# Alternating score tiles and an earlier exponential in the second half of a self-attention

## What was changed

The scores of pairs 5 to 7 go alternately to `st[1]` and `st[0]`; a pair's scores wait for the shift of the pair that last used the same tile. The first attention output moves one pair later and, with the first mixture input, from `st[1]` to `st[0]`. ScalarE takes pair 4's exponential ahead of the loop and, in the loop, the exponential of pair j + 1 ahead of the copies of pair j. VectorE's order is as it was.

```diff
+        def score_tile(j):
+            return st[j % 2 if j > HP else 0]
...
             def self_scores(j):
...
-                wait(pe, sig["fsub"], j)
+                wait(pe, sig["fsub"], j if j <= HP else j - 1)
+                if j == HP + 1:
+                    pe.wait_ge(sig["fv"], 4)
...
-                        last = mm(st[0][64 * a:64 * a + SP, g, 0:GB * S], fq_t[r, 2 * j + a, :], k_blk[r, 2 * j + a, :])
+                        last = mm(score_tile(j)[64 * a:64 * a + SP, g, 0:GB * S], fq_t[r, 2 * j + a, :], k_blk[r, 2 * j + a, :])
...
             def attention_output(c):
                 pe.wait_ge(sig["fo"], HP * (c + 1))
-                pe.wait_ge(*((sig["fv"], 4), (sig["fpt"], 2 * NP))[c])
+                pe.wait_ge(*((sig["fsub"], NP - 1), (sig["fpt"], 2 * NP))[c])
...
-                if j == HP + 1:
+                if j == NP - 2:
                     attention_output(0)
...
             def score_max(j):
-                dv.tensor_reduce(s_max[j % 2][:, :, :], scores_of(st[0]), AX, ALU.max).then_inc(sig["fmax"], 1)
+                dv.tensor_reduce(s_max[j % 2][:, :, :], scores_of(score_tile(j)), AX, ALU.max).then_inc(sig["fmax"], 1)
...
+            self_exp(HP)
             for j in range(HP, NP):
-                self_exp(j)
+                if j + 1 < NP:
+                    self_exp(j + 1)
                 take_probs(j)
                 take_output(j - 1)
                 round_weights(j - 2)
```

More of the change, by code:

```diff
@@ L794, in attention_output @@
                 pe.wait_ge(sig["fo"], HP * (c + 1))
-                pe.wait_ge(*((sig["fv"], 4), (sig["fpt"], 2 * NP))[c])
+                pe.wait_ge(*((sig["fsub"], NP - 1), (sig["fpt"], 2 * NP))[c])
                 for j in half_pairs[c]:
-                    last = mm((st[1][0:PT, 0, :], mx[1])[c][0:PT, (j % HP) * D:(j % HP + 1) * D],
+                    last = mm((st[0][0:PT, 0, :], mx[1])[c][0:PT, (j % HP) * D:(j % HP + 1) * D],
                               fo_t[:, j * PT:(j + 1) * PT], fwo_t)
@@ L804, in mixture_input @@
                     pe.wait_ge(sig["gates"], 1)
-                normed_transposes(c, (st[1][:, 1, :], mx[0][:, :])[c], sig["r2_ps"])
+                normed_transposes(c, (st[0][:, 1, :], mx[0][:, :])[c], sig["r2_ps"])
             def gate_logits(c):
@@ L1100, in score_shift @@
                 wait(dv, sig["fexp"], j - 1)
-                dv.tensor_tensor(s_rel[j % 2][:, :, :].rearrange("p (g h) k -> p g h k", g=2), scores_of(st[0]),
+                dv.tensor_tensor(s_rel[j % 2][:, :, :].rearrange("p (g h) k -> p g h k", g=2), scores_of(score_tile(j)),
                                  bc(s_max[j % 2][:, :, :], [128, 2, GB, S], 3), ALU.subtract).then_inc(sig["fsub"], 1)
@@ L1205, in add_attention @@
                 step(dv.tensor_tensor(xn3[:, p, :], xn3[:, p, :],
-                                      (st[1][0:PT, 0, :], mx[1][0:PT, :])[c].rearrange("p (j d) -> p j d", d=D), ALU.add))
+                                      (st[0][0:PT, 0, :], mx[1][0:PT, :])[c].rearrange("p (j d) -> p j d", d=D), ALU.add))
                 sum_squares(c, c + 3)
@@ L1474, in mixture_take @@
                 ac.wait_ge(sig["r2_ps"], c + 1)
-                ac.activation(r2_t[:, halves[c]], (st[1][:, 1, 0:HALF], mx[0][:, 0:HALF])[c], ACT.Copy, scale=ln2) \
+                ac.activation(r2_t[:, halves[c]], (st[0][:, 1, 0:HALF], mx[0][:, 0:HALF])[c], ACT.Copy, scale=ln2) \
                     .then_inc(sig["r2"], 1)
```

## The computation

```python
q = (x @ wq.T).reshape(B, S, num_heads, D)      # 16 heads of 8
k = (x @ wk.T).reshape(B, S, num_heads, D)
v = (x @ wv.T).reshape(B, S, num_heads, D)
scores = jnp.einsum('bqhd,bkhd->bhqk', q, k) * scale
probs = jax.nn.softmax(scores, axis=-1)
out = jnp.einsum('bhqk,bkhd->bqhd', probs, v).reshape(B, S, H)
h = x + out @ wo.T
h = h + _moe(_rmsnorm(h, ln2_w), ...)           # top 2 of 8 experts
```

## Where the time went without the edit

| what | value |
|---|---|
| median of three runs | 616.16 us (615.74 to 620.0) |
| the profiled execution: its time, its span | 622.82 us, 620.9 us |
| busy share of the span: PE, DVE, ACT, POOL | 92%, 61%, 54%, 37% |
| chain that ended last, by engine | PE 84%, DVE 7%, ACT 4% |
| self-attention of pairs 4 to 7 | about 517 to 537 us of the span |
| granted clock of TensorE, 520 to 525 us and 525 to 535 us | 0.66 and 1.00 |

### One profiled run, no edit

One profiled execution on the slowest core, in us unless ns is written; L12 is line 12 of the kernel. 1 busy time (PEld: TensorE's weight loads), 2 busy tenths in 40 slices (PEclk: granted clock), 3 DMA queues, 4 the chain that ended last, 5 costly groups with the idle time before them and its releaser, 6 DMA issues.

```text
span 620.9 us, 15971 instructions
## 1 busy us (share of the span) xinstructions
PE 572.2 (92%) x6090; PEld 442.3 (71%) x6090; DVE 377.7 (61%) x769; ACT 332.3 (54%) x459; POOL 227.3 (37%) x189
## 2 busy tenths in 40 slices
PE   1999768899999999999999999999998898699996
PEld 1557723687777787787787787787786574589996
DVE  4651257557666667667667667667745467666664
ACT  1321334476666676676676666666655255536321
POOL 2550059536336336336336336336122105500000
PEclk9999958799999999999999999999998758989999
DMA  8234107026736736736636736735700030000001
GB/s 277 96 75 87 50 2 149 4 85 134 170 98 133 163 91 142 165 90 141 162 95 139 168 92 136 168 95 119 150 2 2 14 124 2 1 1 2 1 0 31
DMA packets 19933, 56.69 MB, mean 91 GB/s; under 512 B 4534, under 2 KB 12855, under 8 KB 19636
## 3 DMA queue, kind: packets, MB, share of 16 engines
q1 hardware_dynamic: 19892, 56.15, 38.3%
HBM read 18.81 MB, written 0.46 MB: 31 GB/s over the span
## 4 chain that ended last, share of the span: by engine, by line
PE 84%; DVE 7%; ACT 4%; DMA 2%; issue 2%; SPq 1%; DVEq 0%; ACTq 0%
PE st L451 27%; PE mx L451 19%; PE ms L451 18%; PE pv L451 18%; DVE part_max L1009 3%; DMA ctx<-in_ctx_t 2%; PE mx L769 1%; ACT q_stack L1306 1%; DVE xn L898 1%; DVE s_max L1095 1%; DVE ffn L1144 0%; DVE x_sb L992 0%; ACT w_hi L1471 0%; PE st L735 0%; DVE s_rel L1101 0%
## 5 line engine op out<-in xcount | busy, mean ns | idle before, releaser
L1009 DVE TENSOR_REDUCE part_max<-mx 128x1 f32<-128x500 f32 x329 | 219.8, 677 | 124.7 <-PE mx L451 124.7
L1311 ACT ACTIVATE p<-st 125x896 f32<-125x896 f32 x192 | 176.0, 917 | 93.2 <-PE st L451 87.6
L451 PE MATMUL mx<-k_hi,q_blk 128*128 128x500 f32 x329 | 158.8, 492 | 3.0 <-DVE part_max L1009 0.7
L451 PEld LDWEIGHTS st<-q_stack,k_stack 97*125 97x125 f32 x768 | 112.4, 191 | 19.1 <-issue 12.1
L451 PE MATMUL st<-q_stack,k_stack 97*125 97x224 f32 x768 | 119.5, 278 | 0.6 <-ACT q_stack L1306 0.6
L451 PE MATMUL pv<-p,v 125*32 125x112 f32 x3072 | 94.7, 263 | 1.4 <-ACT p L1311 1.4
L1562 POOL TENSOR_TENSOR k_hi<-k_f,ones 128x500 fp32r<-128x500 f32 x48 | 49.0, 1020 | 102.8 <-ACT k_f L1295 63.0
L451 PEld LDWEIGHTS mx<-k_hi,q_blk 128*128 128x128 f32 x329 | 62.4, 193 | 33.8 <-DVE part_max L1009 28.7
L451 PEld LDWEIGHTS pv<-p,v 125*32 125x32 f32 x3072 | 70.9, 110 | 20.5 <-issue 14.4
L1565 POOL TENSOR_TENSOR k_lo<-k_f,k_hi 128x500 fp32r<-128x500 f32 x48 | 60.2, 1255 | 3.8
L1596 POOL TENSOR_TENSOR u_col<-u_mask 128x112 f32<-128x112 f32 x16 | 6.7, 419 | 137.5 <-DVE u_mask L1048 133.0
(11 more groups left out here) (210 smaller groups left out, 650.6 us busy)
## 6 DMA issues: line engine op xcount, KB each, us to landing
k_stack<-k_hi SPq DMA_DIRECT2D x128, 187.5 KB, 4.7
ctx<-in_ctx_t SPq DMA_DIRECT2D x48, 250.0 KB, 2.7
k_stack<-k_lo SPq DMA_DIRECT2D x64, 187.5 KB, 4.8
w<-in_w SPq DMA_DIRECT2D x1, 2048.0 KB, 7.9
fw<-in_fw SPq DMA_DIRECT2D x1, 1029.0 KB, 11.8
conv_sb<-in_conv_w SPq DMA_DIRECT2D x1, 768.0 KB
xw<-in_xw SPq DMA_DIRECT2D x1, 516.0 KB, 10.7
mw<-in_mw SPq DMA_DIRECT2D x1, 450.5 KB, 9.1
```

The lines of the kernel that those rows point to most:

```text
L451: return pe.matmul(o, lhs, rhs, start=start, stop=stop, skip_group_check=True)
L1009: dv.tensor_reduce(part, scores, AX, ALU.max).then_inc(mx_read, 1)
L1311: ac.activation(split(p_sb[s % PB][:, :]), st[s % 2][0:CK, :, 0:HALF], ACT.Exp) \
```

## Expected

The prediction took a dependency cycle through VectorE, ScalarE and TensorE as the bound: from pair 4's shift to pair 7's last copy, terms summed to 22 to 23.3 us against 15.3, 6.7 to 8 us lost, giving 624 us, from 620.5 to 627.5.

## Timing with the edit

Slower: a run takes 1.8% more time than it did.

| kernel | time | ratio to before |
|---|---|---|
| before, in the runs of this comparison | 617.56 us median (615.74 to 620.0) | |
| after | 629.21 us median (627.22 to 629.5) | 1.0179, 95% interval 1.0132 to 1.0226 |

The change costs 11 to 12 us. The two profiled executions differ by less, 620.9 and 627.6 us of span, because the one of before spent 4.5 us more ahead of the change: its pair 4 scores start at 517.42 us, those of after at 512.88 us. From there to the end 103.5 us pass before and 114.7 after, 11.2 us more.

A forecast was written before the change was run, and what follows sets the result against it.

The forecast's parts named there:

- The direction and the loop: Pairs 4 to 7: overlapping steps become one loop over three engines, 6.7 to 8 us lost; slower by over 1% 0.78.
- The strongest other way: Pairs 4 to 7: value products finish early enough that divides never hold VectorE, only the head start remains; 615 us.
- What edge closes the loop: On VectorE, the next maximum and shift stand behind the divide, which waits for the value product; 6.9 us to shift 6.
- divide and mask: On VectorE between the value product and pair 6's maximum: divide 0.62 us, mask 1.14 us.
- TensorE's terms: TensorE's pieces in the sum: value product rest 0.77 us, scores 1.0 to 1.8, attention output and half the transposes 1.7 to 2.3.
- the rest of a value product: On TensorE behind the copies and ahead of the divide: 0.77 us.
- the attention output with half of pair 7's transposes: On TensorE, ahead of pair 7's last copies: 1.7 to 2.3 us, an estimate from the eight-matmul product.
- the first key mask: On VectorE between shift 4 and shift 5, ahead of pair 5's maximum: 1.14 us.
- TensorE's wait of 2.43 us: Ahead of pair 5's scores: the change frees this wait and pulls that pair's maximum about 1.3 us ahead.
- about 3 us of idling a turn: TensorE idles about 3 us in each loop, so the upper half of the 6.7 to 8 us loss is likelier.

## Review

### Why the kernel became slower, and where the prediction held and failed

The main cause is ScalarE's order. In the new order it takes the exponential of pair j + 1 ahead of the copies of pair j, while the other engines still put pair j's value product and divide ahead of the next maximum. Shift, exponential, copies, value product, next scores or divide, maximum and shift then follow one another. With ScalarE's order alone put back, the kernel took 1.0007 of the time before (0.9975 to 1.0038). With that order alone put into the kernel before, it took 1.0154 (1.0119 to 1.0188). With the order kept, but scores issued earlier on TensorE and divides later on VectorE, it took 1.0018 (0.9992 to 1.0044). The tiles and the moved attention output don't explain the loss: both were in the kernel that took 1.0007.

**The direction and the loop were right.** The prediction named this loop: each exponential behind the shift, the copies behind the exponential, the value product behind the copies, the divide behind the product, and the next maximum and shift behind the divide. Before the change VectorE was held 0.9 us in all, between pair 4's shift and pair 7's last copy, by reciprocals waiting for value products; after it, 10.9 us. Waits of that stretch, first of before, then of after (engine and line, waited for: total us, times, longest):

```profile
DVE r_den L1109 <- PE pv L451: 0.9, 2, 0.7
```

```profile
DVE r_den L1115 <- PE pv L455: 10.9, 3, 3.7
```

The strongest other way, that the divides never hold VectorE and only the head start of pair 5's scores remains, is refuted by the same line. The Trainium skill states in "TensorE: Matmul & The Clock Gate", section "Architectural detail: the array is 16× 32×32, not 1× 128×128", that ScalarE's and VectorE's queues are strictly first in, first out. The trace agrees: VectorE sat up to 3.7 us ahead of one divide with nothing taken past it.

**What edge closes the loop was half right.** The prediction put pair 6's maximum behind pair 4's divide and the key mask. In the trace of after it waited 0.61 us longer, for the scores, which stand behind the value product on TensorE and took 1.77 us at the slow clock. With 17 matmuls that nobody reads put into TensorE's waits, which took 1.0102 of the time before (1.0056 to 1.0148), the scores took 0.98 us, and the divide and the mask were the last ones, as predicted. That the wrong edge left the size of this piece alone is luck: divide and mask were counted at 1.76 us together, and the scores with their hand-off took 1.77.

**The step that failed is the size of TensorE's terms.** The prediction added up the pieces of the loop. It counted the rest of a value product, behind the copies, at 0.77 us, three times, from a piece of trace at full clock, and widened only two terms for the slow clock: the scores from 1.0 to 1.8 us, and the attention output with half of pair 7's transposes from 1.7 to 2.3. After the change the granted clock was 0.50 for the whole of 520 to 540 us, and the rest of the value product took 1.55 to 1.56 us each time, 2.4 us more over the three. From the end of pair 6's value product to pair 7's last copy 4.3 us passed where 2.8 to 3.4 were counted: the attention output took 2.05 us and the transposes 1.91, and all eight of them stood on this path, not half. The scores, 1.77 us, were inside their range. The table has the pieces from shift end to shift end, in us; the last column is the changed kernel with the 17 idle-time matmuls, at a clock of 1.00:

| piece | before | predicted | after | after, clock held at 1.00 |
|---|---|---|---|---|
| shift 4 to shift 5 | 4.19 | 3.2 | 2.82 | 2.82 |
| to shift 6 | 4.59 | 6.9 | 7.67 | 6.76 |
| to shift 7 | 3.73 | 6.2 to 7.0 | 7.54 | 5.96 |
| to pair 7's last copy | 2.86 | 5.6 to 6.2 | 7.85 | 5.37 |
| sum | 15.37 | 22 to 23.3 | 25.88 | 20.91 |

At full clock even the low end of the predicted sum, 22 us, is 1.1 us above the measured 20.91, so other terms were too large: the first key mask was counted at 1.14 us, the mean of three of different lengths, and took 0.78. That these offset a part of the miss is luck. The loss of 10.5 us in this stretch has two parts: some 5.5 us from the loop itself (20.91 against 15.37) and some 5.0 us from TensorE running it at 1.2 GHz (25.88 against 20.91). The split is rough, as the stretch before the change ran at a mean clock of 0.90 and not 1.00, and one key mask took 0.57 us longer in the run with the idle-time matmuls.

What brought the clock down isn't shown. The prediction took TensorE's wait of 2.43 us ahead of pair 5's scores as freed; it was moved. After the change TensorE waited 0.60 us ahead of these scores and 1.79 us ahead of pair 4's transposes, and the clock fell while those transposes ran (0.88 from 517 to 518 us, 0.50 from 518), before the loop's first turn. Behind the same two waits, with ScalarE's order put back and so without such a loop, it was still 1.00 some 1.4 us after those transposes had begun and then fell (0.58 from 520 to 521 us); with scores issued earlier and divides later it stayed at 1.00 up to pair 7's last copy. From then on TensorE waited 1.8 us ahead of each value product of pairs 4 to 6 (about 3 us of idling a turn were predicted), and the clock did not come back up until 541 us. The Trainium skill describes, in "TensorE: Matmul & The Clock Gate", section "HAM oscillation — how this bites in real kernels", a matmul kernel that waits for a DMA in each turn of its loop and starts every turn at the slow clock. The trace here has a wait for ScalarE's copies in each turn and 0.50 in all four windows of 5 us, but it does not show that these waits kept the clock down: with ScalarE's order put back the clock was 0.51 from 520 to 530 us with TensorE busy throughout.

The prediction saw the slow clock and gave it at most 1.4 us, the width of its two ranges; it was about 5. That is the main part of why 624 us, with a range up to 627.5, stood against 629.21 measured: the stretch lost 10.5 us where at most 8 were counted. Some 0.7 us more came behind the stretch, 0.5 of it before the first expert product. Another 1.4 us lies in the kernel before, whose median was 616.16 us when the prediction was made and 617.56 in the comparison, with single runs from 615.74 to 620.0.

**The aim of the change was not reached even with the loop cut.** With scores issued earlier on TensorE and divides later on VectorE, the last shift came 2.6 us earlier (9.94 us behind shift 4, against 12.51), but the last copy came 2.5 us later behind it (5.37 against 2.86), since the copies of pair 6 stood behind exponential 7 and pair 7's transposes behind the attention output.

### What to carry to other kernels

An earlier place in one engine's program helps only if what it now stands ahead of is not needed, through other engines, by the instruction that it waits for one turn later: write down one turn as a chain over all engines and see whether it closes on itself. When the rows show a slow clock in or ahead of such a loop, cost every TensorE piece in it at the slow clock, from rows at that clock, and not only the first one. A stage that is shortened at its start can give all of it back at its tail, so follow the change to the instruction that releases the next stage.

### What the runs showed of the hardware that was not expected

More work shortened the changed kernel's stretch: 17 matmuls without use, of 128 x 128 by 128 x 256, went with a granted clock of 1.00 in place of 0.54 and 20.91 us in place of 25.88. And a busy TensorE was no sign of a fast one: with ScalarE's order put back it was busy, by the profile, for 10.00 of the 10 us from 520 to 530 us, at a granted clock of 0.51.

The length of VectorE's key mask depended on GpSimd. Of the 24 masks of pairs 4 to 7 in the six traces, 21 began at least 0.3 us before the end of a GpSimd instruction, ended 0.47 to 0.48 us behind that end and took 0.78 to 1.39 us. The other three began with GpSimd idle, or within 0.05 us of the end of its instruction, and took 0.61 to 0.62 us. So the mean of 1.14 us in the kernel before was no price for a mask in another place.
